# Routing of a mixture of experts, three quarters of it moved into the attention before it

## The chip, the cores and the metric

The kernel runs on one core of a Trainium2 chip. The metric is device time of the whole kernel in microseconds: 2772.19 is the median of three runs of the kernel before (2767.14 to 2773.80). The kernel drives five engines with programs of their own: TensorE (matmuls), VectorE, ScalarE, GpSimd and SyncE, which issues DMAs. They meet through semaphores only.

## What is computed

The reference runs two layers on 8 sequences of 512 tokens of width 128. Layer 0 is a rotary attention with 16 heads of width 8, followed by a block that holds a second attention and a mixture of experts. This block is what the change touches:

```python
xn = _rmsnorm(x, gamma1)
...
attn_out = ctx @ o_w + o_b + xn                 # second attention, 16 heads of width 64, causal
an = _rmsnorm(attn_out, gamma2)
shared = gelu(an @ sh_w1 + sh_b1) @ sh_w2 + sh_b2
aff = softmax(an @ router_w + router_b)         # 31 experts
topv, topi = top_k(aff, 3)
gates = sum(one_hot(topi) * topv)
h = gelu(einsum('bsd,edh->besh', an, re_w1) + re_b1)
routed = einsum('bse,besh,ehd->bsd', gates, h, re_w2) + einsum('bse,ed->bsd', gates, re_b2)
return shared + routed + an + attn_out
```

Layer 1 (a delta-rule mixer with its gates, and a second mixture with 8 experts) follows and is the same in both kernels.

## The kernel before

The kernel is a sequence of stages (`program`, L3172): `prepare`, `attn0`, `attn1` (the second attention), `route`, `experts0`, `join0`, and then layer 1. Each stage is a block with one hand-written program per engine. A stage ends when all engines have reached its end (`Signals.close`), so nothing of the next one starts earlier.

**`attn1`** (L792) works through 64 pairs of heads (`n`, 8 pairs for each of 8 sequences), each in three steps (`g = 3n + k`). A step takes one or two query blocks from `BLOCKS`. TensorE computes scores two steps ahead (L913, L918), VectorE takes their maxima (L1010), ScalarE the exponentials (L1105), GpSimd scales by the reciprocal of the sum (L1077), TensorE transposes (L931), ScalarE and VectorE copy (L1118, L1024), and once a pair TensorE multiplies by the values (L945) into the bank `Y`, from which VectorE writes `cx` (`biased`, L1031). Score banks are two, so scores of step g wait for the exponentials of g - 2. Beside this, TensorE projects queries and keys of pair n + 2 (L887) and values (L902) into the bank `X`, VectorE turns them by the rotary tables (`rotate`, L999 to L1003) and GpSimd adds the two products (`rotated`, L1070). After the eighth pair of a sequence TensorE multiplies by the output weights (`output`, L955) into `Y`, and VectorE adds the result to `acc` (`add`, L1036). All orders are written out by hand in the loops over g. SyncE meanwhile loads the constants of routing (`rc`) and clears `x0`, the table of the experts' rows in memory (31 regions of 4096 rows), 62 pieces of 1 MB in the order of memory, some ahead of each sequence's load.

**`route`** (L1145) takes the 32 blocks of 128 tokens in four rounds of eight (two sequences). In a round ScalarE sums squares (L1317) and takes a root (L1323), VectorE writes the norm `an` (`normed`, L1207) and adds it to `acc` (L1213), TensorE transposes it (L1362) and multiplies by the router's weights (L1370), VectorE subtracts the maximum (`logits`), ScalarE takes the exponential, VectorE picks three experts one after the other (`choose`, L1225 to L1241), TensorE counts ranks within each expert (L1385, L1387), VectorE turns them into slots (`place`, L1253 to L1259), and GpSimd scatters each block three times to its slots in `x0`, by 24 indirect DMAs (L1191). Between these stands the shared expert: hidden layer (L1378, gelu L1345), gate products (L1244 to L1248) and their transposes (L1394, copied by L1353), output (L1402, L1403), and its sum (`shared`, L1265). After the last round `plan` (L1269 to L1294) works out which expert owns which tile. The ranks of a round go on from `offs`, the counts of the rounds before it.

**`experts0`** (L1410) loads tiles of 256 rows from `x0` (L1437) at places that `plan` wrote.

## Time and profile before

| | us |
|---|---|
| median of three runs | 2772.19 |
| lowest and highest | 2767.14, 2773.80 |
| the profiled execution | 2774.31 |
| its span, first to last instruction | 2772.7 |
| the second attention, in the span | 488 to 1284 |
| routing, in the span | 1285 to 1456 |
| the experts of layer 0 | 1456 to 1574 |

Over the span TensorE is busy 73%, VectorE 66%, ScalarE 42%, GpSimd 36%, at a mean granted TensorE clock of 0.81 of full speed. These are averages over stages with different limits, so the timeline and the stretches of the two stages have to be read apart. In the rows below, L12 is line 12 of the kernel before, `DVE` is VectorE, `ACT` ScalarE, `POOL` GpSimd, `PE` TensorE, `PEld` its weight loads and `SPq` the queue of SyncE. A row that ends in a bracket gives the idle time of the engine just before it and what ended it. Names lose their buffer numbers: `a_nmax` is any of the four.

### The profile page before, as it was taken

How to read it: one execution, taken by the hardware profiler on the slowest of the kernel's cores; microseconds unless marked ns; L12 is line 12 of the kernel's file. 1: busy time of each engine (PE TensorE's matmuls, PEld its weight loads, DVE VectorE, ACT ScalarE, POOL GpSimd, SP SyncE). 2: the span in 40 equal slices, each digit the busy share in tenths (PEclk: the TensorE clock that was granted, in tenths of full speed). 3: DMA queues.
4: the chain of work that ended last, by engine and by line, in shares of the span. 5: the costliest groups of instructions: out<-in, count | busy, mean ns of one | idle time of the engine just before them, and what ended most of it. 6: DMA issues, size and time to landing. Idle time of an engine off the chain costs nothing. (4 is left out here: it accounts for less than half of the span.)

```text
span 2772.7 us, 45103 instructions
## 1 busy us (share of the span) xinstructions
PE 2030.8 (73%) x15997; PEld 1323.3 (48%) x15997; DVE 1824.4 (66%) x3684; ACT 1176.1 (42%) x2565; POOL 998.3 (36%) x1227
## 2 busy tenths in 40 slices
PE   5388888799999999996738623764346648759990
PEld 3244444365665666564527523432234425448880
DVE  8788887567677777774625353897967649933334
ACT  3366656456556555654302232441122226523330
POOL 4612120455556555651763474000000016733330
PEclk8699999899999999997558855885565657869995
DMA  3311220952244130000118642234233121225543
GB/s 113 101 36 35 37 42 7 241 186 99 74 156 156 62 111 5 1 1 1 47 45 256 210 98 74 68 94 160 76 103 89 45 49 36 51 81 182 183 151 95
DMA packets 208744, 253.30 MB, mean 91 GB/s; under 512 B 80134, under 2 KB 185770, under 8 KB 207178
## 3 DMA queue, kind: packets, MB, share of 16 engines
q1 hardware_dynamic: 173834, 201.69, 24.8%
q0 software_dynamic: 15008, 34.31, 4.2%
q10 hardware_dynamic: 19680, 14.42, 1.7%
q8 instruction: 130, 2.13, 0.3%
q14 instruction: 92, 0.75, 0.1%
HBM read 193.03 MB, written 125.41 MB: 115 GB/s over the span
## 5 line engine op out<-in xcount | busy, mean ns | idle before, releaser
L1105 ACT ACTIVATE a_p<-a_s_ps,a_nmax 128x512 f32<-128x512 f32 (+3 forms) x512 | 267.5, 534 | 87.2 <-DVE a_nmax L1010 87.2
L1077 POOL TENSOR_SCALAR a_p<-a_p,a_rden 128x512 f32<-128x512 f32 (+3 forms) x512 | 262.7, 532 | 9.9 <-DVE a_rden L1017 9.8
L696 DVE TENSOR_REDUCE a_shift<-a_s_ps 128x2 f32<-128x1024 f32 (+3 forms) x256 | 202.2, 820 | 52.7 <-PE a_s_ps L603 50.8
L1010 DVE TENSOR_REDUCE a_nmax<-a_s_ps 128x2 f32<-128x1024 f32 (+3 forms) x256 | 203.3, 815 | 19.9 <-PE a_s_ps L918 19.3
L1118 ACT COPY a_e<-a_pt_ps 128x1024 f32<-128x1024 f32 (+2 forms) x192 | 153.7, 800 | 145.6 <-PE a_pt_ps L931 90.4
L761 ACT ACTIVATE a_e<-a_s_ps 128x1024 f32<-128x1024 f32 (+1 forms) x192 | 166.0, 884 | 108.2 <-PE a_s_ps L603 108.1
L931 PEld LDWEIGHTS a_pt_ps<-ident,a_p 128*128 128x128 f32 x1280 | 146.4, 141 | 112.7 <-issue 70.3
L913 PE MATMUL a_s_ps<-a_kT,a_qT 64*128 64x512 f32 (+3 forms) x1024 | 190.6, 468 | 7.2 <-ACT a_p L1105 2.6
L931 PE MATMUL a_pt_ps<-ident,a_p 128*128 128x128 f32 x1280 | 172.9, 274 | 6.7 <-ACT a_e L1118 6.7
L3141 DVE TENSOR_TENSOR f_act<-f_silu,f_gu 128x256 f32<-128x256 f32 x156 | 65.8, 422 | 168.8 <-ACT f_silu L3120 168.6
L1070 POOL TENSOR_TENSOR a_qT<-a_t 128x512 f32<-128x512 f32 x64 | 81.3, 1270 | 228.0 <-DVE a_t L1003 228.0
L945 PE MATMUL a_y_ps<-a_e,a_v 128*64 128x512 f32 (+3 forms) x1024 | 154.8, 445 | 1.3 <-ACT a_e L1118 1.3
L887 PE MATMUL a_x_ps<-a_xT,a_w 128*128 128x512 f32 x256 | 146.8, 656 | 7.2 <-DMA a_xT<-xfT_d 4.8
L3019 POOL DMA_INDIRECT y_d<-f_yr,f_xr x78 | 74.7, 957 | 181.3 <-DVE f_yr L3134 169.4
L1070 POOL TENSOR_TENSOR a_kT<-a_t 128x512 f32<-128x512 f32 x64 | 81.0, 1266 | 135.2 <-DVE a_t L1003 135.2
L3120 ACT ACTIVATE f_silu<-f_gu 128x256 f32<-128x256 f32 x156 | 59.8, 383 | 155.5 <-PE f_gu L3083 154.5
L1191 POOL DMA_INDIRECT x_d<-r_an,r_slot x96 | 95.0, 989 | 82.7 <-DVE r_slot L1259 53.8
L603 PE MATMUL a_s_ps<-halfb 64*128 64x128 bf16 x2048 | 123.8, 224 | 0.0
L913 PEld LDWEIGHTS a_s_ps<-a_kT,a_qT 64*128 64x128 f32 x1024 | 84.7, 186 | 61.0 <-issue 44.5
L2230 POOL MEMSET c_inv<- 128x4096 f32 x1 | 3.5, 3511 | 305.3 <-POOLq L82 305.3
L1105 ACT ACTIVATION_READ_ACCUMULATOR a_p<-a_s_ps,a_nmax 128x1 f32 x512 | 106.8, 209 | 0.0
L603 PEld LDWEIGHTS a_s_ps<-halfb 64*128 64x128 bf16 x2048 | 92.5, 99 | 27.7 <-issue 3.4
(503 smaller groups left out, 5035.9 us busy)
## 6 DMA issues: line engine op xcount, KB each, us to landing
f_w<-in_wgud SPq DMA_DIRECT2D x39, 768.0 KB, 4.3
l_band<-in_fir_long SPq DMA_DIRECT2D x16, 768.0 KB, 4.1
x_w<-in_w POOLq DMA_DIRECT2D x78, 128.5 KB, 3.8
x_xr<-x_d SPq DMA_DIRECT2D x78, 128.0 KB, 3.8
y_d<-x_yr ACTq DMA_DIRECT2D x78, 128.0 KB, 3.8
parts_d<-p_parts SPq DMA_DIRECT2D x16, 384.0 KB, 2.5
a_qs<-parts_d SPq DMA_DIRECT2D x96, 64.0 KB
a_ks<-parts_d SPq DMA_DIRECT2D x96, 64.0 KB
```

The costliest lines, as they stand in the source:

```text
L603: last = nc.tensor.matmul(out[:, h, at:at + P], st["halfb"][hh, 0, z, :], st["halfb"][hh, kind, z, :], start=False, stop=z == 1, skip_grou ...
L696: last = nc.vector.tensor_reduce(shift[n % 2][:, i, :], bank_of("q", g)[:, :, c:c + (i + 1) * P], AX.X, ALU.max, negate=True)
L761: nc.scalar.activation(e[n % 4][:, :, at:at + w], bank_of("k", g)[:, :, 0:w], ACT.Exp, scale=scale)\
L887: nc.tensor.matmul(X[:, :], w[:, k, c * P:(c + 1) * P], xT[b % 2][:, :], start=True, stop=True)\
L913: nc.tensor.matmul(out[:, h, c:c + width(i)], qT[s][hh, i * P:(i + 1) * P], kT[s][hh, 0:width(i)], start=(at == 0), stop=False, skip_group ...
L931: last = nc.tensor.transpose(pt_ps[:, h, at], p[g % 4][:, h, at], st["ident"][:, :])
L945: last = nc.tensor.matmul(Y[hh, j * P:S], v_[s][:, j, at:at + D1], e[n % 2][:, h, j, j * P:S], start=(j == 0), stop=(j == NB - 1), skip_gr ...
L1010: last = nc.vector.tensor_reduce(nmax[g % 4][:, 2 * at:2 * at + 2], s_ps[g % 2][:, :, c:c + width(i)], AX.X, ALU.max, negate=True)
L1070: nc.gpsimd.tensor_tensor(dst[:, :], t1[c][:, :], t2[c][:, :], ALU.add).then_inc(rot_ready, 1)
L1077: last = nc.gpsimd.tensor_scalar(piece, piece, rden[g % 4][:, 2 * at + h:2 * at + h + 1], 1.0, ALU.mult, ALU.mult)
L1105: last = nc.scalar.activation(p[g % 4][:, h, c:c + width(i)], s_ps[g % 2][:, h, c:c + width(i)], ACT.Exp, bias=nmax[g % 4][:, col], accum_ ...
L1118: last = nc.scalar.copy(e[n % 2][:, :, 0:i + 1, i * P:(i + 1) * P], pt_ps[:, :, c:c + width(i)].rearrange("p h (j q) -> p h j q", q=P))
```

## The change

Rounds 0 to 2 of routing (the first six sequences) move from `route` into `attn1`, cut into small pieces. Round r begins at pair 18 + 16 r, when its two sequences have been summed, and its pieces stand at 14 consecutive pairs (m = 0 to 13), at most a few instructions at each of the three steps of a pair: squares and root on ScalarE, norm, choices and slots on VectorE, transposes, logits and ranks on TensorE. TensorE's pieces write the bank `Y`, which they share with the values and the output; `y_read` hands it back. The scatters of rounds 0 and 1 stand on GpSimd at the six pairs from m = 14 on, two after the scaling of steps 0 and 1. The 24 scatters of round 2 stay in `route`, at its start.

`route` keeps the last round's norm, logits, choices, ranks, slots and scatters, and the shared expert with its gate products for all four rounds. The norm `an` now lies in the buffer `hsT`, which is written only later. The clears are half as large and go by row range: the first 1024 rows of all 31 regions, which is as far as a rank of round 0 can reach, before the third sequence's load, and so on.

```diff
+GROUP = 2 * NB
+EARLY = 3
-ZROWS = 2048
+ZROWS = GROUP * P
...
+        FIRST = 2 * NPAIR + 2
+        USES = (3, 4, 5, 7, 12)
...
-            cleared = 0
+            def clear(c):
+                row = c % NE * REGION + c // NE * ZROWS
+                sp.dma_start(d["x0"][row:row + ZROWS, :].rearrange("(p i) c -> p (i c)", p=P), d["zeros0"])\
+                    .then_inc(x0_cleared, 16)
+            for c in range(NE):
+                clear(c)
             for b in range(2, B):
-                upto = chunks * (b - 1) // (B - 2)
-                for c in range(cleared, upto):
-                    sp.dma_start(d["x0"][c * ZROWS:(c + 1) * ZROWS, :].rearrange("(p i) c -> p (i c)", p=P), d["zeros0"])\
-                        .then_inc(x0_cleared, 16)
-                cleared = upto
+                for c in range(NE + (chunks - NE) * (b - 2) // (B - 2), NE + (chunks - NE) * (b - 1) // (B - 2)):
+                    clear(c)
                 sp.wait_ge(qk_done, 2 * NPAIR * (b - 1))
                 load_x(b)
...
+                after(pe, y_read, uses(n))
...
+            def routing(n):
+                r, m = routed(n)
+                if m not in USES:
+                    return
+                pe.wait_ge(cx_ready, n)
+                if m in (3, 5):
+                    pe.wait_ge(an_ready, r + 1)
+                    for t in range(NB):
+                        last = nc.tensor.transpose(Y[:, t * P:(t + 1) * P], an[:, r * GROUP + (m - 3) * 2 + t, :],
+                                                   st["ident"][:, :])
+                    last.then_inc(anT_done, 1)
+                elif m in (4, 7):
+                    pe.wait_ge(route_in, 16 * len(rc))
+                    pe.wait_ge(y_read, uses(n - 1))
+                    for t in range(NB):
+                        last = nc.tensor.matmul(Y[:, t * NE:(t + 1) * NE], anT[:, t * P:(t + 1) * P], rc["wr"][:, :],
+                                                start=True, stop=True)
+                    last.then_inc(lg_done, 1)
+                else:
+                    pe.wait_ge(both_ready, r + 1)
+                    nc.tensor.matmul(Y[:, 0:GROUP * NE], below_b[:, :], both[:, :, :].rearrange("p t e -> p (t e)"),
+                                     start=True, stop=False, skip_group_check=True)
+                    for i in range(GROUP):
+                        last = nc.tensor.matmul(Y[:, (i + 1) * NE:(GROUP + 1) * NE].rearrange("p (t e) -> p t e", e=NE),
+                                                ones_b[:, :], bc(both[:, i, :], GROUP - i), start=False,
+                                                stop=i == GROUP - 1, skip_group_check=True)
+                    last.then_inc(rank_done, 1)
...
+            def routing(n, k):
+                r, m = routed(n)
+                tiles = slice(r * GROUP, (r + 1) * GROUP)
...
+                elif (m, k) in ((1, 2), (2, 0)):
+                    if m == 1:
+                        v.wait_ge(rms_ready, r + 1)
+                        step(nc.vector.reciprocal(rr[:, :], rms[:, :]))
+                    for t in range((m - 1) * NB, m * NB):
+                        last = nc.vector.scalar_tensor_tensor(out=an[:, r * GROUP + t, :], in0=st["acc"][:, r * GROUP + t, :],
+                                                              scalar=rr[:, t:t + 1], in1=rc["gamma"][:, :],
+                                                              op0=ALU.mult, op1=ALU.mult)
+                    if m == 2:
+                        last.then_inc(an_ready, 1)
+                elif m == 2:
+                    v.wait_ge(an_ready, r + 1)
+                    some = slice(r * GROUP + (k - 1) * NB, r * GROUP + k * NB)
+                    step(nc.vector.tensor_tensor(st["acc"][:, some, :], st["acc"][:, some, :], an[:, some, :], ALU.add))
+                elif (m, k) in ((4, 2), (7, 2)):
+                    half = m // 7
+                    v.wait_ge(lg_done, 2 * r + half + 1)
+                    nc.vector.tensor_tensor(lg[:, half * NB:(half + 1) * NB, :],
+                                            Y[:, 0:NB * NE].rearrange("p (t e) -> p t e", e=NE),
+                                            bc(rc["rb"][:, :], NB), ALU.add).then_inc(y_read, 1)
+                elif (m, k) == (8, 0):
+                    v.wait_ge(y_read, uses(n))
+                    step(nc.vector.tensor_reduce(top[:, :], lg[:, :, :], AX.X, ALU.max))
+                    nc.vector.tensor_tensor(lg[:, :, :], lg[:, :, :], bc(top[:, :], NE, 2), ALU.subtract).then_inc(lg_ready, 1)
+                elif (m, k) == (8, 2):
+                    v.wait_ge(ex_ready, r + 1)
+                    step(nc.vector.tensor_reduce(dsum[:, :], lg[:, :, :], AX.X, ALU.add))
+                    step(nc.vector.reciprocal(rec[:, :], dsum[:, :]))
+                    step(nc.vector.tensor_tensor(lg[:, :, :], lg[:, :, :], bc(rec[:, :], NE, 2), ALU.mult))
+                elif m in (9, 10, 11):
+                    c = m - 9
+                    vmax = gate[:, c, tiles]
+                    if k == 0:
+                        step(nc.vector.tensor_reduce(vmax, lg[:, :, :], AX.X, ALU.max))
+                        step(nc.vector.tensor_tensor(eq[:, :, :], lg[:, :, :], bc(vmax, NE, 2), ALU.is_equal))
+                    elif k == 1:
+                        step(nc.vector.tensor_tensor(key[:, :, :], eq[:, :, :], bc(rc["down"][:, :], GROUP), ALU.mult))
+                        step(nc.vector.tensor_reduce(kmax[:, :], key[:, :, :], AX.X, ALU.max))
+                    else:
+                        step(nc.vector.tensor_tensor(hot[:, c, tiles, :], key[:, :, :], bc(kmax[:, :], NE, 2), ALU.is_equal))
+                        if c < TOPK - 1:
+                            step(nc.vector.scalar_tensor_tensor(out=lg[:, :, :], in0=hot[:, c, tiles, :], scalar=-4.0,
+                                                                in1=lg[:, :, :], op0=ALU.mult, op1=ALU.add))
+                elif (m, k) == (12, 0):
+                    step(nc.vector.tensor_tensor(eq[:, :, :], hot[:, 0, tiles, :], hot[:, 1, tiles, :], ALU.add))
+                    nc.vector.tensor_tensor(both[:, :, :], eq[:, :, :], hot[:, 2, tiles, :], ALU.add).then_inc(both_ready, 1)
+                elif (m, k) == (12, 2):
+                    v.wait_ge(rank_done, r + 1)
+                    step(nc.vector.tensor_tensor(key[:, :, :], Y[:, 0:GROUP * NE].rearrange("p (t e) -> p t e", e=NE),
+                                                 bc(rc["offs"][:, :], GROUP), ALU.add))
+                    nc.vector.tensor_tensor(rc["offs"][:, :], rc["offs"][:, :], Y[:, GROUP * NE:(GROUP + 1) * NE], ALU.add)\
+                        .then_inc(y_read, 1)
+                elif m == 13:
+                    if k == 0:
+                        v.wait_ge(y_read, uses(n))
+                    step(nc.vector.tensor_tensor(eq[:, :, :], key[:, :, :], hot[:, k, tiles, :], ALU.mult))
+                    step(nc.vector.tensor_reduce(st["slotf"][:, k, tiles], eq[:, :, :], AX.X, ALU.add))
+                    if k == 2:
+                        nc.vector.tensor_copy(st["slot0"][:, :, tiles], st["slotf"][:, :, tiles]).then_inc(slot_ready, 1)
...
                     add(n // NPAIR - 1)
+                if k == 0 and n < n_pairs:
+                    routing(n, 0)
                 if g + 2 < steps:
                     maxima(g + 2)
+                if k and n < n_pairs:
+                    routing(n, k)
...
+            def scatter(n, k):
+                r, m = divmod(n - (FIRST + 14), 2 * NPAIR)
+                if k == 2 or n < FIRST + 14 or m >= GROUP * TOPK // 4:
+                    return
+                if m == 0 and k == 0:
+                    gp.wait_ge(slot_ready, r + 1)
+                    gp.wait_ge(x0_cleared, 16 * NE * (r + 1))
+                for i in range(4 * m + 2 * k, 4 * m + 2 * k + 2):
+                    t, c = r * GROUP + i // TOPK, i % TOPK
+                    nc.gpsimd.indirect_dma_start(
+                        out=d["x0"], out_offset=bass.IndirectOffsetOnAxis(ap=st["slot0"][:, c, t:t + 1], axis=0),
+                        in_=an[:, t, :], in_offset=None).then_inc(spread, 16)
...
                 scale(g)
+                scatter(n, k)
...
+            def routing(n, k):
+                r, m = routed(n)
+                if m == 0 and k < 2:
+                    if k == 0:
+                        a.wait_ge(acc_ready, 2 * r + 2)
+                        after(a, ms_ready, r)
+                    for t in range(k * NB, (k + 1) * NB):
+                        last = nc.scalar.activation(an[:, r * GROUP + t, :], st["acc"][:, r * GROUP + t, :], ACT.Square,
+                                                    accum_out=ssq[:, t:t + 1])
+                    if k == 1:
+                        last.then_inc(ssq_ready, 1)
+                elif (m, k) == (1, 1):
+                    a.wait_ge(ms_ready, r + 1)
+                    nc.scalar.activation(rms[:, :], ms[:, :], ACT.Sqrt).then_inc(rms_ready, 1)
+                elif (m, k) in ((3, 2), (5, 2)):
+                    a.wait_ge(anT_done, 2 * r + (m - 3) // 2 + 1)
+                    after(a, lg_done, 2 * r + (m - 3) // 2)
+                    nc.scalar.copy(anT[:, :], Y[:, :]).then_inc(y_read, 1)
+                elif (m, k) == (8, 1):
+                    a.wait_ge(lg_ready, r + 1)
+                    nc.scalar.activation(lg[:, :, :], lg[:, :, :], ACT.Exp).then_inc(ex_ready, 1)
...
-            for b in range(rounds):
-                gp.wait_ge(slot_ready, b + 1)
+            for b in range(EARLY - 1, rounds):
+                after(gp, slot_ready, b - last_round + 1)
...
-            normed(0)
+            normed(last_round)
+            gated(0)
+            logits(last_round)
+            choose(last_round)
+            place(last_round)
             for b in range(rounds):
-                logits(b)
                 if b + 1 < rounds:
-                    normed(b + 1)
-                if b:
-                    shared(b - 1)
-                choose(b)
-                place(b)
-            shared(rounds - 1)
+                    gated(b + 1)
+                shared(b)
             plan()
...
+            pe.wait_ge(an_ready, 1)
+            turn(0, last_round)
+            pe.wait_ge(anT_ready, 1)
+            for t in range(G):
+                tokens = anT[:, t // NB, t % NB * P:(t % NB + 1) * P]
+                last = nc.tensor.matmul(lg_ps[:, t * NE:(t + 1) * NE], tokens, wr[:, :], start=True, stop=True)
+            last.then_inc(lg_done, 1)
+            turn(1, 0)
+            for b in range(rounds):
+                pe.wait_ge(anT_ready, b + 2)
+                for i in range(2):
+                    after(pe, h_ready, 2 * b + i)
+                    nc.tensor.matmul(sh_ps[:, :], ws[:, 0:P], anT[:, i, :], start=True, stop=True).then_inc(sh_done, 1)
+                if b + 1 < rounds:
+                    turn(b + 2, b + 1)
+                if b == 0:
+                    ranks()
```

On VectorE, in the attention, one and a half steps of a pair stood like this (maximum `a_nmax`, rotation `a_sw` and `a_t`, `cx` from the values):

```order
L1024 COPY a_e<-a_pt_ps 128x2x128
L1010 TENSOR_REDUCE a_nmax<-a_s_ps 128x2
L999 STREAM_SHUFFLE a_sw<-a_x_ps 128x512
L1000 SCALAR_TENSOR_TENSOR a_t<-a_x_ps,a_w,a_cosq 128x512
L1003 SCALAR_TENSOR_TENSOR a_t<-a_sw,a_w,a_sinq 128x512
L1017 RECIPROCAL a_rden<-a_den 128x4
L1010 TENSOR_REDUCE a_nmax<-a_s_ps 128x2
L1031 TENSOR_SCALAR a_cx<-a_y_ps,a_wo 128x512
```

and in a pair that makes a first choice (the tenth pair of a round, m = 9) like this (`a_lg` the affinities, `gate` their maximum, `a_eq` and `a_key` the marks):

```order
L1082 COPY a_e<-a_pt_ps 128x2x128
L1142 TENSOR_REDUCE gate<-a_lg 128x8
L1143 TENSOR_TENSOR a_eq<-a_lg,gate 128x248
L1068 TENSOR_REDUCE a_nmax<-a_s_ps 128x2
L1057 STREAM_SHUFFLE a_sw<-a_x_ps 128x512
L1058 SCALAR_TENSOR_TENSOR a_t<-a_x_ps,a_w,a_cosq 128x512
L1061 SCALAR_TENSOR_TENSOR a_t<-a_sw,a_w,a_sinq 128x512
L1075 RECIPROCAL a_rden<-a_den 128x4
L1068 TENSOR_REDUCE a_nmax<-a_s_ps 128x2
L1145 TENSOR_TENSOR a_key<-a_eq,rc_down 128x248
L1146 TENSOR_REDUCE a_kmax<-a_key 128x8
L1089 TENSOR_SCALAR a_cx<-a_y_ps,a_wo 128x512
```

Two instructions now stand ahead of a step's maximum and two between the next maximum and `cx`; the rest of the order is the same.

On GpSimd, in the attention, the order was scaling of steps 2 and 0, sum of the queries, scaling of step 1, sum of the keys:

```order
L1070 TENSOR_TENSOR a_kT<-a_t 128x512
L1077 TENSOR_SCALAR a_p<-a_p,a_rden 128x256 x2
L1077 TENSOR_SCALAR a_p<-a_p,a_rden 128x512 x2
L1070 TENSOR_TENSOR a_qT<-a_t 128x512
L1077 TENSOR_SCALAR a_p<-a_p,a_rden 128x384 x2
```

and is in the first six pairs after a round's slots (`x_d` is the table `x0`):

```order
L1205 TENSOR_TENSOR a_kT<-a_t 128x512
L1212 TENSOR_SCALAR a_p<-a_p,a_rden 128x256 x2
L1212 TENSOR_SCALAR a_p<-a_p,a_rden 128x512 x2
L1226 DMA x_d<-hsT,slot 126976x128 x2
L1205 TENSOR_TENSOR a_qT<-a_t 128x512
L1212 TENSOR_SCALAR a_p<-a_p,a_rden 128x384 x2
L1212 TENSOR_SCALAR a_p<-a_p,a_rden 128x128 x2
```

Two scatters stand ahead of each sum of a rotation.

On TensorE, in `route`, the piece between two output products (shared hidden layer, next norm's transposes, logits, ranks by width):

```order
L1378 MATMUL r_sh_ps<-r_anT,rc_ws 128x512 x2
L1362 MATMUL r_anT_ps<-ident,r_an 128x128 x8
L1370 MATMUL r_lg_ps<-rc_wr,r_anT 128x31 x8
L1385 MATMUL r_rank_ps<-r_both,r_below_b 128x248
L1387 MATMUL r_rank_ps<-r_both,r_ones_b 128x248
L1387 MATMUL r_rank_ps<-r_both,r_ones_b 128x217
L1387 MATMUL r_rank_ps<-r_both,r_ones_b 128x186
L1387 MATMUL r_rank_ps<-r_both,r_ones_b 128x155
L1387 MATMUL r_rank_ps<-r_both,r_ones_b 128x124
L1387 MATMUL r_rank_ps<-r_both,r_ones_b 128x93
L1387 MATMUL r_rank_ps<-r_both,r_ones_b 128x62
L1387 MATMUL r_rank_ps<-r_both,r_ones_b 128x31
```

is in the second round now:

```order
L1551 MATMUL r_sh_ps<-r_anT,rc_ws 128x512 x2
L1526 MATMUL r_anT_ps<-ident,hsT 128x128 x8
L1559 MATMUL r_gT_ps<-ident,r_gates 32x128 x8
L1567 MATMUL r_out_ps<-rc_ws,r_hsh 128x128
L1568 MATMUL r_out_ps<-rc_b2x,r_gT 128x128
```

Logits and ranks are gone from between the hidden layer and the gate transposes; the output products follow at once.

## Rows read from the trace of the kernel before

**Rows 1.** Stretches: length, each engine's busy us (instructions), granted clock, DMA share, GB/s.

```profile
560.00:570.00 10.00, 9.92 (x67) 5.36 (x68) 8.07 (x16) 6.17 (x19) 5.56 (x9) 1.00 0.02 7
...
900.00:1000.00 100.00, 99.42 (x701) 61.84 (x700) 69.20 (x139) 58.51 (x165) 55.26 (x85) 1.00 0.36 119
...
1350.00:1380.00 30.00, 23.03 (x80) 14.97 (x79) 20.80 (x55) 8.44 (x12) 22.73 (x24) 0.56 0.16 50
```

**Rows 2.** Timeline of one pair in the attention: start us, us, engine, instructions [idle before].

```profile
1200.53 1.04 PE L931 MATMUL a_pt_ps<-ident,a_p 128*128 128x128 f32 x8
...
1201.49 1.14 PE L913 MATMUL a_s_ps<-a_kT,a_qT 64*128 64x384 f32 x8
...
1202.84 1.29 DVE L1010 TENSOR_REDUCE a_nmax<-a_s_ps 128x2 f32<-128x768 f32 x2
...
1204.09 2.26 POOL L1077 TENSOR_SCALAR a_p<-a_p,a_rden 128x256 f32<-128x256 f32 x4
...
1206.78 0.23 ACT L1105 ACTIVATION_READ_ACCUMULATOR a_p<-a_s_ps,a_nmax 128x1 f32 x1
...
1207.15 1.13 PE L913 MATMUL a_s_ps<-a_kT,a_qT 64*128 64x512 f32 x4
...
1210.72 0.75 DVE L1031 TENSOR_SCALAR a_cx<-a_y_ps,a_wo 128x512 f32<-128x512 f32 x1 [0.96 <-PE a_y_ps L945]
...
1212.53 1.14 PE L913 MATMUL a_s_ps<-a_kT,a_qT 64*128 64x384 f32 x8
```

**Rows 3.** Timeline from the attention's last sum to the experts' first load.

```profile
1283.48 0.69 DVE L1036 TENSOR_TENSOR acc<-acc,a_y_ps 128x512 f32<-128x512 f32 x1 [7.57 <-PE a_y_ps L955]
...
1285.12 0.31 ACT L1317 ACTIVATE r_sq<-acc 128x128 f32<-128x128 f32 x1 [13.98 <-PEq L82]
...
1298.47 0.42 DVE L1218 TENSOR_TENSOR r_lg<-r_lg_ps,rc_rb 128x248 f32<-128x248 f32 x1 [5.67 <-PE r_lg_ps L1370]
...
1305.50 0.41 DVE L1225 TENSOR_REDUCE r_den<-r_ex 128x8 f32<-128x248 f32 x1
...
1315.39 1.15 PE L1387 MATMUL r_rank_ps<-r_both,r_ones_b 128*128 128x248 bf16 x8
...
1320.31 0.18 DVE L1259 CAST r_slot<-slotf 128x24 uint32<-128x24 f32 x1
...
1418.58 0.79 PE L1403 MATMUL r_out_ps<-rc_b2x,r_gT 32*128 32x128 f32 x2
...
1425.24 0.22 DVE L1294 CAST base<-r_lg_ps 1x78 int32<-1x78 f32 x1
...
1443.75 0.96 POOL L1191 DMA_INDIRECT x_d<-r_an,r_slot  x1 [0.30 <-issue]
...
1455.86 3.69 SPq L1437 DMA_DIRECT2D x_xr<-x_d  x4
```

**Rows 4.** Timeline of TensorE alone in routing.

```profile
1320.06 0.49 PE L1402 MATMUL r_out_ps<-rc_ws,r_hsh 128*128 128x128 f32 x2 [1.14 <-ACT r_gT L1353]
...
1336.86 2.08 PE L1378 MATMUL r_sh_ps<-r_anT,rc_ws 128*128 128x512 f32 x2 [0.78 <-ACT r_hsh L1345]
...
1371.32 1.97 PE L1370 MATMUL r_lg_ps<-rc_wr,r_anT 128*128 128x31 f32 x16 [1.16 <-ACT r_anT L1330]
...
1385.68 0.77 PE L1402 MATMUL r_out_ps<-rc_ws,r_hsh 128*128 128x128 f32 x2 [0.87 <-DVE acc L1265]
...
1390.72 0.79 PE L1403 MATMUL r_out_ps<-rc_b2x,r_gT 32*128 32x128 f32 x2
```

**Rows 5.** Groups by line in routing: busy us, mean ns of one, idle before.

```profile
L1191 POOL DMA_INDIRECT x_d<-r_an,r_slot x96 | 95.0, 989 | 82.7 <-DVE r_slot L1259 53.8 <-issue 29.0
```

**Rows 6.** Two lines of the gate stage on VectorE, one on GpSimd: min/median/max ns.

```profile
L2822 DVE TENSOR_TENSOR g_on<-g_o,g_rrt x8: 693/1102/1105, 2321.0 to 2455.9; 128x512 f32<-128x512 f32 x8
...
L2823 DVE TENSOR_TENSOR g_on<-g_on,g_nw x8: 692/1636/1641, 2322.2 to 2456.6; 128x512 f32<-128x512 f32 x8
...
L2742 POOL TENSOR_TENSOR g_o<-g_o,g_term x24: 1261/1589/1607, 2301.7 to 2452.5; 128x512 f32<-128x512 f32 x24
```

More of the change, by code:

```diff
@@ L832, in width, with routed, uses @@
             return (i + 1) * P
+        def routed(n):
+            r, m = divmod(n - FIRST, 2 * NPAIR)
+            return (r, m) if n >= FIRST and r < EARLY else (0, -1)
+        def uses(n):
+            return sum(FIRST + r * 2 * NPAIR + m <= n for r in range(EARLY) for m in USES)
         @block.sync
@@ L983, in _ @@
                         output(n // NPAIR - 1)
+                    if n < n_pairs:
+                        routing(n)
                 if 1 <= g <= steps:
@@ L1091, in _ @@
                     rotated(n + 2, 1)
+            gp.wait_ge(spread, 16 * TOPK * GROUP * (EARLY - 1))
         @block.scalar
@@ L1142, in _ @@
                     copy_v(n + NB)
+                if n < n_pairs:
+                    routing(n, k)
 def route(nc, d, st):
-    G = 2 * NB
+    G = GROUP
     rounds = NT // G
     N1 = NE + 1
+    last_round = rounds - 1
     with ExitStack() as ctx:
@@ L1193, in _ @@
                             in_=an[:, t, :], in_offset=None).then_inc(spread, 16)
-            gp.wait_ge(spread, 16 * TOPK * NT)
+            gp.wait_ge(spread, 16 * TOPK * G * (rounds - EARLY + 1))
         @block.vector
@@ L1227, in choose @@
                 step(nc.vector.tensor_tensor(rem[:, :, :], ex[:, :, :], bc(rden[:, :], NE, 2), ALU.mult))
-                after(v, gT_done, b)
                 for k in range(TOPK):
@@ L1241, in choose, with gated @@
                 nc.vector.tensor_tensor(both[:, :, :], pair[:, :, :], h2, ALU.add).then_inc(both_ready, 1)
+            def gated(b):
+                h0, h1, h2 = (st["hot0"][:, k, blocks(b), :] for k in range(TOPK))
+                after(v, gT_done, b)
                 g = gates[:, :, 0:NE]
@@ L1345, in _ @@
                     nc.scalar.activation(hsh[:, i, :], sh_ps[:, :], ACT.Gelu, bias=ws[:, 2 * P:2 * P + 1]).then_inc(h_ready, 1)
-                if b + 1 < rounds:
-                    turned(b + 1)
-                if b + 2 < rounds:
-                    squares(b + 2)
                 a.wait_ge(gT_done, b + 1)
@@ L1357, in _, with turn @@
         def _(pe):
-            def turn(b):
-                pe.wait_ge(an_ready, b + 1)
-                after(pe, anT_ready, b)
+            def turn(i, b):
+                after(pe, anT_ready, i)
                 for t in range(G):
@@ L1363, in turn, with ranks @@
                 last.then_inc(anT_done, 1)
-            def logits(b):
-                pe.wait_ge(anT_ready, b + 1)
-                after(pe, lg_ready, b)
-                for t in range(G):
-                    tokens = anT[:, t // NB, t % NB * P:(t % NB + 1) * P]
-                    last = nc.tensor.matmul(lg_ps[:, t * NE:(t + 1) * NE], tokens, wr[:, :], start=True, stop=True)
-                last.then_inc(lg_done, 1)
-            turn(0)
-            logits(0)
-            for b in range(rounds):
-                for i in range(2):
-                    after(pe, h_ready, 2 * b + i)
-                    nc.tensor.matmul(sh_ps[:, :], ws[:, 0:P], anT[:, i, :], start=True, stop=True).then_inc(sh_done, 1)
-                if b + 1 < rounds:
-                    turn(b + 1)
-                    logits(b + 1)
-                pe.wait_ge(both_ready, b + 1)
-                after(pe, slot_ready, b)
+            def ranks():
+                pe.wait_ge(both_ready, 1)
                 flat = both[:, :, :].rearrange("p t e -> p (t e)")
```

76 lines of the change are left out of this document (44 added, 32 removed).

## The prediction

> **What bounds the kernel now.** I read the busy times stretch by stretch first, because the change touches two stages with different limits. In the second attention TensorE is busy 99.42 of 100 us at a granted clock of 1.00, VectorE 69.20, GpSimd 55.26 [rows 1]: every microsecond of TensorE work put there shows, and the other engines have room on average only. In routing TensorE is busy 23.03 of 30 us at a clock of 0.56 and VectorE 20.80 [rows 1]: no engine is full, so this is a chain.
>
> The timeline of one pair of heads in the attention tells how much room there is. A pair lasts 1212.53 - 1201.49 = 11.04 us. The scores at 1201.49 are followed at once by the maxima on VectorE (1202.84 to 1204.13) and the exponentials on ScalarE (their last record ends at 1207.01), and the scores at 1207.15 want the buffer freed by these [rows 2]. That edge has about 0.1 us of slack: whatever makes VectorE late for this maximum stops TensorE. VectorE's own gaps are (100 - 69.20) x 11.04/100 = 3.4 us a pair, an output's wait of some 7 us every eighth pair included; I use 2.9 for a pair without one (3.4 less a good half of 7/8). One of them is the 0.96 us before L1031.
>
> In routing, the timeline shows the first slots at 1320.49, the last shared output at 1419.4, the plan's last cast at 1425.46, the last scatter issued at 1443.75, and the first load of the experts at 1455.86 [rows 3]. So the end is set by the scatters: four rounds, each released by its own choices, 24 scatters each. The stage lasts 1455.9 - 1285.1 = 170.8 us.
>
> **Routing after the change.** Only the last round's norm, logits, choices and ranks are left here, in the place of the first. Its logits are there at 1298.5 as before [rows 3]. What stood between (the next round's norm) is gone, so the choices start at about 1300.2 and not at 1305.5; they take 9.7 us to the ranks (1305.50 to 1315.2), the ranks 1.3 and the slots 3.4: slots at about 1315 in place of 1320.5. GpSimd starts with the third round's 24 scatters at 1285.5. A scatter costs (95.0 + 29.0)/96 = 1.29 us [rows 5], so 48 of them end at 1285.5 + 62 = 1347.5, and have landed by 1351. The scatters are no longer the end.
>
> What is late next is the shared expert, whose four rounds now follow each other on TensorE. One round at the 1.2 GHz level: first hidden matmul with its wait for the gelu 2.08 + 0.78, the second 1.9, eight transposes 2.1 (twice the 1.04 of rows 2), eight gate transposes 1.9, the wait for their copy 1.14, two output halves of 5.8 (1385.68 to 1391.5) with 0.87 between them [rows 4]: 22.3 us. The first round's outputs end near 1327 (ranks until 1311.4, then 1.9 + 1.14 + 5.8 + 0.87 + 5.8). Two rounds of 22.3 and a last one without the transposes, 20.2, lead to 1392; the plan takes 6.1 more (1419.4 to 1425.5, rows 3), 1398. The granted clock lifts it somewhat: before, two short stretches ran at the 2.4 GHz level (the 0.49 us matmuls at 1320.06, the 1.97 us logits at 1371.32, rows 4); as much again is worth 3 us. After the last instruction of the attention the next stage began 1.0 us later (1284.17 to 1285.12, rows 3), while behind the last scatter it took 11 us. With the scatters long landed I take 1 to 2 us: experts begin at about 1396. **Minus 60 us.** Bounds: minus 48, if all of it runs at 1.2 GHz and the 10 us gap stays; minus 85, if all runs at 2.4 GHz (round 13.4 us, end 1371).
>
> **TensorE work put into the attention.** A round brings eight transposes (1.04 us for eight at this clock, rows 2), eight logit matmuls (1.97 us, rows 4) and nine rank matmuls (1.3 us at the lower clock, so 0.7): 3.7 us, for three rounds 11.2. They come as 15 groups, each with a weight load of some 0.16 us ahead that nothing covers: 2.4. **Plus 14 us**, bounds 11 and 21 (each group also waits half a microsecond for the bank that it shares with the values).
>
> **VectorE work put into the attention.** A round of routing costs VectorE 20.80 x 28.8/30 = 20 us (28.8 between rank groups); without gate products (2.1) and output sums (1.4), which stay, 16.5, and with the small gaps of a chain of dependent steps about 18. Over 14 pairs the average of 1.3 us fits into 2.9, but it isn't spread evenly: the pairs that choose hold six steps of 0.45 us, 2.7 us.
>
> Then there is a price that the attention of before never paid. Beside GpSimd's tensor work, VectorE's L2822 took 1.10 us where the shortest took 0.69, and L2823 1.64 against 0.69 [rows 6]: both read two tiles from SBUF, and took 0.41 and 0.95 us longer, while GpSimd's L2742 went from 1.26 to 1.59. In the attention the only such instruction is the second product of a rotation, for which GpSimd itself waits. The new steps stand where GpSimd scales: after the maxima at 1204.13 it works from 1204.09 to 1206.35, in pieces of 0.46 to 0.69 us [rows 2]. About 28 of a round's VectorE instructions read two tiles. I take 0.38 us each, near the lower row, since these pieces are half as long as L2742. The Trainium skill, page "SBUF — State Buffer", section "Who interferes with whom", says that a VectorE instruction with two SBUF inputs contends with a GpSimd instruction that reads SBUF. By that rule the trace agrees in gate stage rows; for scaling pieces no row shows it yet. Scatters don't count in this: beside a busy VectorE they took 0.99 us on average [rows 5], against 0.95 to 0.96 in the undisturbed tail [rows 3].
>
> Excess over the 2.9 us, pair by pair of a round: norm 2.3 + 6 x 0.38, 1.7 over; first and second choice 2.7 + 4 x 0.38, 1.3 over each; third 0.5; slots 2.8 + 3 x 0.38, 1.0; the others together 1.1: 6.9 us, for three rounds **plus 21 us**, all of it on TensorE by the edge with 0.1 us. Bounds: 0 (the gaps take everything) and 3 x (18 + 28 x 0.38) = 86 (they take nothing).
>
> **Scatters and clears in the attention.** GpSimd has 55.26% of 11.04 = 6.1 us a pair; four scatters add 5.2, 11.3 against 11.04. Twelve pairs at 0.26: **plus 3 us**, bounds 0 and 12. What is queued behind a scatter is a rotation's sum or a scaling, wanted by TensorE only 1.4 us later or more. ScalarE's copies, squares and two table loads a round sit in its 40% of idle time; I cost them at nothing, and up to 2 us a round if they delay the exponentials. The clears move the same bytes in halves, but 46 halves (24 MB) instead of ten whole pieces (10.5) stand ahead of the third sequence's load. The ten, with the fills, were issued from about 500 and done by 560 us (DMA share 0.02, rows 1); 2.3 times 60 us ends by 640. The load is released after 560 and wanted nine pairs, 99 us, later. Nothing.
>
> **Sum.** The profiled execution took 2774.3 us, 2772.7 of them span; 2774.3 - 60 + 14 + 21 + 3 = 2752. It lay 2.1 us above the median of the runs, so I forecast 2750 us.
>
> **The rivals.** (a) *The gaps take VectorE's work*: new steps are two at a time, at places where VectorE waited; against it speaks the edge without slack. Then -60 + 14 + 3: 2729. (b) *TensorE's clock rises in routing*, since its rounds now follow each other. For it: in the attention, where TensorE is full, the clock is 1.00. Against: a steady round of before had it busy 23 of 30 us at 0.56 [rows 1], and the halves from 1385.68, back to back, ran at the lower level throughout [rows 4]. Then -85 + 38: 2725, and with (a) 2704. (c) *The other side*: each two-input step of VectorE waits for GpSimd as long as L2823 did, 0.95 us. 3 x 28 x 0.95 = 80 us of VectorE time on top of 54, of which gaps of 14 x 3 x 2.9 = 122 us hide little, since they lie elsewhere in the pair; with half of the 134 shown, +14 + 67 + 12, less 48: 2817. It decides from an addition of 60 us to the attention on, that is 43 of stalls, or 1 us in each of the 42 routing pairs. (d) *It does not shorten routing as said*, because the gap before the experts and the lower clock both stay: 2774 - 48 + 38 - 2 = 2762.
>
> **How the numbers follow.** About 0.3% (8 us) is what a measurement tells from no change. Forecast 0.45, (a) 0.17, (b) 0.13, (c) 0.12, (d) 0.13. The forecast's own spread puts a tenth of it within 0.3%, (d) half: same 0.11. Faster 0.77, slower 0.12. Range 2710 to 2778: it leaves out (a) with (b) below and (c) above.
>
> **What would show it.** Right: in the attention the pairs of the norm, the first two choices and the slots last 12 to 13 us, those with TensorE groups 11.6 to 12.3, the first 18 stay at 11.04; VectorE's two-tile steps take 0.7 to 0.8 us in place of 0.42; the experts' first load comes about 110 us after routing's first instruction, with the last scatter 40 us earlier, and the plan last. Wrong: two-tile steps at 0.42 (a), rounds of the shared expert of 14 us (b), choosing pairs over 14 us (c), routing over 120 us (d).

## The result and the profile after

The changed kernel took 2728.07 us (median of 4 runs, 2725.97 to 2732.72), the kernel before 2771.98 beside it: a ratio of 0.9846, interval 0.9833 to 0.9858. The forecast was 2750. The direction and the range held; the gain is 44 us where 22 were forecast.

The timeline of the changed kernel from the attention's last sum to the experts' first load answers to [rows 3]:

```profile
1307.78 0.69 DVE L1094 TENSOR_TENSOR acc<-acc,a_y_ps 128x512 f32<-128x512 f32 x1 [7.57 <-PE a_y_ps L982]
1309.52 0.31 ACT L1501 ACTIVATE r_sq<-acc 128x128 f32<-128x128 f32 x1 [14.05 <-PEq L84]
...
1338.98 0.17 DVE L1437 CAST slot<-slotf 128x24 uint32<-128x24 f32 x1
...
1349.53 2.08 PE L1551 MATMUL r_sh_ps<-r_anT,rc_ws 128*128 128x512 f32 x2
...
1369.99 2.08 PE L1551 MATMUL r_sh_ps<-r_anT,rc_ws 128*128 128x512 f32 x2
...
1370.34 0.95 POOL L1367 DMA_INDIRECT x_d<-hsT,slot  x1 [0.30 <-issue]
...
1410.84 0.69 DVE L1443 TENSOR_TENSOR acc<-acc,r_out_ps 128x512 f32<-128x512 f32 x1 [6.01 <-PE r_out_ps L1568]
...
1416.62 0.22 DVE L1472 CAST base<-r_lg_ps 1x78 int32<-1x78 f32 x1
1418.67 20.81 SPq L1602 DMA_DIRECT2D x_xr<-x_d  x19
```

The attention ends 24.3 us later (1283.48 there). Routing takes 1418.67 - 1309.52 = 109.15 us in place of 170.74: 61.6 less. The last scatter is issued at 1370.34, 73 us earlier; the plan is the end, and the first load follows its cast by 2.05 us and not by 30. From that load to the end of the span it was 2772.7 - 1455.86 = 1316.8 us and is 2727.4 - 1418.67 = 1308.7, 8.1 less. Together with 0.1 between the stages: -45.3, the difference of the spans.

In the attention the start of the write to `cx` (L1089 now) marks a pair. Read pair by pair, those without routing last 11.04 us as before. The pair of each round in which ScalarE begins the squares lasts 11.38 to 11.44. Those with a TensorE piece grow by 0.49 (four transposes), 0.65 (four logits) and 0.78 (ranks), 3.06 a round; the softmax pair by 0.64; the first two choices by 0.2 each, the third shrinks by 0.2; the slots' pair doesn't change. The norm's two pairs grow by 1.69 and -0.58 in the first round, but by 4.0 and 1.0 in the second, where scatters stand beside them. Groups by line on VectorE, attention of the changed kernel (busy us, mean ns):

```profile
L1114 DVE SCALAR_TENSOR_TENSOR hsT<-acc,a_rr,rc_gamma 128x128 f32<-128x128 f32 x24 | 13.2, 608 | 0.1
L1122 DVE TENSOR_TENSOR acc<-acc,hsT 128x512 f32<-128x512 f32 x6 | 6.8, 1127 | 0.0
L1145 DVE TENSOR_TENSOR a_key<-a_eq,rc_down 128x248 f32<-128x248 f32 x9 | 4.6, 512 | 0.0
...
L1143 DVE TENSOR_TENSOR a_eq<-a_lg,gate 128x248 f32<-128x248 f32 x9 | 3.7, 416 | 0.3
...
L1150 DVE SCALAR_TENSOR_TENSOR a_lg<-hot,a_lg 128x248 f32<-128x248 f32 x6 | 3.4, 574 | 0.2
```

The steps of a choice take 0.40 to 0.57 us, not the 0.8 that I had put on those with two tiles. They do stand beside GpSimd's scaling, as I had said. Timeline of a first choice's last step and a second choice's second:

```profile
852.04 2.84 POOL L1212 TENSOR_SCALAR a_p<-a_p,a_rden 128x256 f32<-128x256 f32 x4
...
852.44 0.57 DVE L1150 SCALAR_TENSOR_TENSOR a_lg<-hot,a_lg 128x248 f32<-128x248 f32 x1
...
853.91 0.42 DVE L1143 TENSOR_TENSOR a_eq<-a_lg,gate 128x248 f32<-128x248 f32 x1
```

It is GpSimd that takes longer there: 2.84 us for four pieces that took 2.26 in [rows 2]. The norm's steps, 0.35 us on average in the routing of the kernel before, take 0.61. Why is seen in the third round, timeline of the norm's first pair:

```profile
1144.22 0.75 DVE L1089 TENSOR_SCALAR a_cx<-a_y_ps,a_wo 128x512 f32<-128x512 f32 x1 [0.94 <-PE a_y_ps L972]
...
1148.81 3.04 DVE L1114 SCALAR_TENSOR_TENSOR hsT<-acc,a_rr,rc_gamma 128x128 f32<-128x128 f32 x4
...
1148.96 1.28 POOL L1205 TENSOR_TENSOR a_kT<-a_t 128x512 f32<-128x512 f32 x1
...
1151.84 0.40 DVE L1082 COPY a_e<-a_pt_ps 128x256 f32<-128x256 f32 x1
...
1153.30 1.09 PE L957 MATMUL a_pt_ps<-ident,a_p 128*128 128x128 f32 x4 [2.26 <-ACT a_e L1269]
...
1154.31 2.08 PE L939 MATMUL a_s_ps<-a_kT,a_qT 64*128 64x512 f32 x4
...
1158.89 0.75 DVE L1089 TENSOR_SCALAR a_cx<-a_y_ps,a_wo 128x512 f32<-128x512 f32 x1 [0.39 <-DVE acc L1122]
```

Four norm steps take 3.04 us because GpSimd, held up by two scatters, makes its sum of the keys (1148.96) just beside them; one of them took 2.03. The copy at 1151.84 is late, ScalarE's copy behind it too, and TensorE idles 2.26 us. After that the scores at 1154.31 take 2.08 us in place of the 1.13 of [rows 2]: TensorE's clock is at its lower level (granted 0.50 from 1154.40 to 1156.00). The pair lasts 14.67 us.

### The profile page after: what moved, and what is told of

The parts are those of the page before. It is cut to its first block and busy times, and to the rows that moved or that the text cites. A ratio compares the mean times of both kernels' runs of the same rounds, so it can differ in the third digit from the quotient of the medians.

```text
span 2727.4 us, 45333 instructions
## 1 busy us (share of the span) xinstructions
PE 2026.2 (74%) x16029; PEld 1318.2 (48%) x16029; DVE 1834.0 (67%) x3692; ACT 1178.4 (43%) x2570; POOL 1011.7 (37%) x1227
## 5 line engine op out<-in xcount | busy, mean ns | idle before, releaser
L1212 POOL TENSOR_SCALAR a_p<-a_p,a_rden 128x512 f32<-128x512 f32 (+3 forms) x512 | 274.4, 552 | 13.8 <-DVE a_rden L1075 12.9
L1068 DVE TENSOR_REDUCE a_nmax<-a_s_ps 128x2 f32<-128x1024 f32 (+3 forms) x256 | 203.1, 814 | 12.9 <-PE a_s_ps L944 12.2
L972 PEld LDWEIGHTS a_y_ps<-a_e,a_v 128*64 128x64 f32 x1024 | 68.7, 138 | 78.3 <-issue 61.3
```

Source lines behind the costliest of these rows:

```text
L972: last = nc.tensor.matmul(Y[hh, j * P:S], v_[s][:, j, at:at + D1], e[n % 2][:, h, j, j * P:S], start=(j == 0), stop=(j == NB - 1), skip_gr ...
L1068: last = nc.vector.tensor_reduce(nmax[g % 4][:, 2 * at:2 * at + 2], s_ps[g % 2][:, :, c:c + width(i)], AX.X, ALU.max, negate=True)
L1212: last = nc.gpsimd.tensor_scalar(piece, piece, rden[g % 4][:, 2 * at + h:2 * at + h + 1], 1.0, ALU.mult, ALU.mult)
```

## Experiments

Each is one edit to the kernel named, and all but e9 are one execution. Parts are compared by stage and by pair, since pairs without the edit repeat to 0.03 us between executions. Excepted are the last three of the stage and the norm's two pairs where scatters stand beside them (14.3 to 15.0 and 12.0 to 12.3 us in the changed kernel, e3, e5 and e6).

**Scatters around the norm** (e1).

```diff
+        LATE = (0, 1, 2, 5, 6, 7)
-                if k == 2 or n < FIRST + 14 or m >= GROUP * TOPK // 4:
+                if k == 2 or n < FIRST + 14 or m not in LATE:
                     return
+                m = LATE.index(m)
```

> The changed kernel, with the scatters of rounds 0 and 1 two pairs of the norm later: they stand at the pairs m = 14, 15 and at m = 0, 3, 4, 5 of the next round, in place of 14, 15, 0, 1, 2, 3; the norm's pairs m = 1 and 2 hold none. Theory G (a step of VectorE costs only where it comes to lie beside a GpSimd instruction): the scatters push the sum of a rotation behind them until it lies beside the norm's steps, which then take up to 2.03 us in place of 0.34. Without scatters there, the pairs m = 1 and 2 of rounds 1 and 2 (15.0 and 12.0, 14.7 and 12.0 us) fall to those of round 0 (12.7 and 10.5), which is 7.5 us less; the pairs m = 4 and 5 grow by at most 0.4 each. Attention about 7 us shorter. Rival S (GpSimd is overfull with four scatters a pair, as in the prediction's term of 3 us): the price moves along with the scatters, and the attention stays within 1.5 us of 808.

2717.35 us. The same pair of the second round and TensorE's wait in it (timeline; 15.0 us and about 2.2 in the changed kernel):

```profile
943.72 0.75 DVE L1090 TENSOR_SCALAR a_cx<-a_y_ps,a_wo 128x512 f32<-128x512 f32 x1 [0.94 <-PE a_y_ps L973]
...
948.31 1.44 DVE L1115 SCALAR_TENSOR_TENSOR hsT<-acc,a_rr,rc_gamma 128x128 f32<-128x128 f32 x4
...
951.20 0.63 PE L958 MATMUL a_pt_ps<-ident,a_p 128*128 128x128 f32 x4 [0.67 <-ACT a_e L1271]
...
956.45 0.75 DVE L1090 TENSOR_SCALAR a_cx<-a_y_ps,a_wo 128x512 f32<-128x512 f32 x1
```

12.73 us, and 10.46 for the next, in both rounds those of the first; the pairs that now hold the scatters do not grow. Rival S falls: a scatter is free there, unless it pushes GpSimd's sum beside VectorE's steps. The norm's pairs give 7.4 of the 10.7 us; routing is 2.8 shorter in this execution, with an unchanged program (104.9 to 109.2 us in the six runs that have it).

**The norm with one input** (e2): gamma left out in the first six sequences.

```diff
-nc.vector.scalar_tensor_tensor(out=an[...], in0=acc[...], scalar=rr[:, t:t + 1], in1=rc["gamma"][:, :], ...)
+nc.vector.tensor_scalar(an[...], acc[...], rr[:, t:t + 1], 1.0, ALU.mult, ALU.mult)
```

> The changed kernel, with the norm in the attention without its weights gamma (left out for the first six sequences), so that its 24 steps read one large tile from SBUF and not two. Theory G: the steps no longer wait for GpSimd. All 24 take about 0.3 to 0.4 us (now up to 2.03); the pair m = 1 falls from 15.0 and 14.7 us in rounds 1 and 2 to about 13, and from 12.7 in round 0 to about 12; m = 2 of rounds 1 and 2 stays near 12.0, since the addition to the sum still reads two tiles. Attention 4 to 6 us shorter. Rival T (the pair is long because ScalarE loads two tables of 1.28 us there and the exponentials come late): the pairs stay within 0.3 us.

2728.86 us. Both fail. The pair fell to 12.2 us in the first round (12.7) and 13.6 in the third; the 14.5 of the second lies within what it shows without this edit. And this one-input step waits as well (line on VectorE in the second round: min/median/max ns):

```profile
L1114 DVE TENSOR_SCALAR hsT<-acc,a_rr x8: 272/346/1931, 949.7 to 953.9; 128x128 f32<-128x128 f32 x8
```

1.93 us beside the sum, 0.27 alone. The Trainium skill, page "SBUF — State Buffer", section "Who interferes with whom", says that `tensor_scalar` can enter a mode that takes both of VectorE's port pairs and then excludes GpSimd; the run agrees, and so did not test what I meant it to. What ScalarE's table loads cost the pair is not separated.

**Six steps of a choice at one place** (e3: ahead of the first maximum of a pair; e5: the second; e6: the third; the change has two ahead of the first, two behind the second, two behind the third).

```diff
-                    if k == 0:
+                    if k == 2:      # e6; 0 in e3, 1 in e5: all six steps, called ahead of maxima(g + 2)
...
-                    elif k == 1:
...
-                    else:
```

> The changed kernel, with the six steps of a choice (m = 9, 10, 11) not two at each of the three steps of a pair, but all six ahead of the first maximum of the pair. Theory G with gaps by place: the gap ahead of that maximum takes about the 0.85 us that stand there now, the other four steps (1.8 us) make the maximum late: the nine pairs grow from 11.2, 11.2, 10.8 to about 13, 13, 12.2 us, the attention by 12 to 16 us. Rival P (the prediction's model: a pair has 2.9 us of gaps on VectorE, wherever a step stands in it): six steps of 0.45 us are 2.7, the pairs stay at 11.2, the attention within 2 us.

> The changed kernel, with the six steps of a choice (m = 9, 10, 11) all ahead of the second of a pair's three maxima (step k = 1), the one whose exponentials free the bank for a 384 and 128 wide step. Theory M (the slack belongs to one edge, not to the pair): the tight edge found in the trace of the kernel before is that of the third maximum, so here the steps cost as little as ahead of the first one: the three pairs and the one before them together within 1 us of what they are in the changed kernel (45.0 us a round), the attention within 3 us. Theory P (2.9 us of gaps in a pair, wherever): the same, within 1 us a round. Theory Z (the edge without slack stands for all three maxima, the prediction's use of it): 1.8 us a pair, the attention 16 us longer.

> The changed kernel, with the six steps of a choice all ahead of the third of a pair's maxima (step k = 2), the one that follows at once on its scores and whose exponentials are followed at once by the next scores. Theory M (only this edge has no slack): about 2.5 us more in each of the nine pairs, less where TensorE has other work to do meanwhile; the attention 12 to 22 us longer. Theory P (2.9 us of gaps in a pair, wherever a step stands): the pairs stay near 11.2 us, the attention within 3 us.

2729.5, 2740.3 and 2768.0 us. Softmax pair and three choices together, first round: 45.0 us in the changed kernel, 45.5, 49.3 and 59.7 here. No single theory holds. Ahead of the first maximum there is room for all six (P); ahead of the second they cost 4.3 a round, nearest to Z's 5.4 (TensorE waits 1.3 to 1.6 us for the bank that the rotation behind them reads); ahead of the third 14.7, more than even M said. In e5 and e6 one of the six also lies beside GpSimd's sum and takes 1.21 us (0.42 in e3), so 0.8 us a pair there is this wait and not the place. A pair of e6, timeline:

```profile
859.48 0.75 DVE L1089 TENSOR_SCALAR a_cx<-a_y_ps,a_wo 128x512 f32<-128x512 f32 x1 [1.09 <-PE a_y_ps L972]
...
862.55 0.39 DVE L1142 TENSOR_REDUCE gate<-a_lg 128x8 f32<-128x248 f32 x1
...
862.98 1.21 DVE L1143 TENSOR_TENSOR a_eq<-a_lg,gate 128x248 f32<-128x248 f32 x1
...
866.18 1.29 DVE L1068 TENSOR_REDUCE a_nmax<-a_s_ps 128x2 f32<-128x768 f32 x2
...
869.56 0.63 PE L957 MATMUL a_pt_ps<-ident,a_p 128*128 128x128 f32 x4 [3.27 <-ACT a_e L1268]
...
875.48 0.75 DVE L1089 TENSOR_SCALAR a_cx<-a_y_ps,a_wo 128x512 f32<-128x512 f32 x1 [2.01 <-PE a_y_ps L972]
```

And its last third as a stretch (columns as in [rows 1]):

```profile
870.00:875.23 5.23, 5.15 (x26) 2.07 (x24) 1.71 (x3) 3.08 (x11) 3.08 (x5) 0.67 0.01 2
```

The six steps begin at 862.55; one, beside the sum, took 1.21 us; the maximum came 3.6 us later, at 866.18, TensorE idled 3.27 us, and then the clock fell: 0.67 over this stretch. So the edge without slack is real, and the change does not touch it: it puts nothing right ahead of that maximum, and what it puts behind the second stands ahead of `cx`, which waited for TensorE anyway (0.96 us in [rows 2]).

**All scatters in routing** (e4).

```diff
-                scatter(n, k)
-            gp.wait_ge(spread, 16 * TOPK * GROUP * (EARLY - 1))
...
-            for b in range(EARLY - 1, rounds):
+            for b in range(rounds):
```

> The changed kernel, with all 96 scatters in the routing stage and none in the attention. Theory G: the attention loses what the scatters cost there by the trace, 0.4 + 2.3 + 1.6 us in round 1's pairs and 0.4 + 1.9 + 1.6 in round 2's, about 8 us. In routing 96 scatters at 1.27 us are 121.5 us from its start, and behind the last one the experts' first load comes 10 to 12 us later, as in the kernel before: the stage takes about 133 us in place of 109, the kernel is about 16 us slower. Rival S (3 us for the scatters in the attention): attention 3 us shorter. Rival E (the gap before the experts does not belong to the scatters): the stage takes about 124 us, the kernel is 7 us slower.

2746.79 us. Timeline, last scatter and first load:

```profile
1423.22 0.96 POOL L1365 DMA_INDIRECT x_d<-hsT,slot  x1 [0.30 <-issue]
1435.35 1.48 SPq L1600 DMA_DIRECT2D x_xr<-x_d  x2
```

Routing takes 133.6 us, the load comes 12.1 us behind the last scatter, and the attention's pairs with the norm are those of e1: as theory G had it. Only the 0.4 us that G put ahead of the norm's two pairs stays (pairs of 11.43 and 11.44 us without any scatter). There TensorE waits for a copy of ScalarE that stands behind four squares, 0.32 us in the changed kernel. The kernel is 18.7 us slower than the changed one (16 expected).

**TensorE's clock in routing** (e7, e8, on the kernel of e1): e7, then e8:

```diff
+            def fill(count):
+                for _ in range(count):
+                    nc.tensor.transpose(rank_ps[:, 0:P], st["ident"][:, :], st["ident"][:, :])
...
+                fill(4)
                 pe.wait_ge(gT_ready, b + 1)
                 for i in range(2):
+                    if i:
+                        fill(3)
```

```diff
-        gT = sb("gT", [N1, 2, S])
+        gT = sb("gT", [P, 2, S])
+        b2f = sb("b2f", [P, P])          # zeros, then b2x in the first rows; gT zero below
-nc.tensor.matmul(out_ps[:, cols], gT[:, i, cols], b2x[:, :], start=False, stop=True)
+nc.tensor.matmul(out_ps[:, cols], gT[:, i, cols], b2f[:, :], start=False, stop=True)
```

> The kernel of the scatters around the norm, and in routing TensorE gets matmuls without use (transposes of the identity into the bank of the ranks, which nobody reads any more) in front of its waits in the shared expert: three before the second hidden matmul, four before the output, three between the output's halves. Theory C (the granted clock of routing follows TensorE's own gaps of 0.8 to 1.1 us, so without them it rises to the upper level): a round of the shared expert takes 13 us or less in place of 20.5, the routing stage 84 to 90 us in place of 105. Theory D (it does not depend on these gaps): a round takes 20.5 + 1.4 = 21.9 us, the stage 109 to 111.

> The kernel of the scatters around the norm, and the second matmul of each output block in routing (gates by the experts' second biases) is given 128 rows in place of 32, the others filled with zeros: the same columns, the same result. Theory H (the outputs' narrow matmuls are what the upper level of the clock ends on, since in the trace of the changed kernel it ends three times in the middle of an output): rounds of the shared expert come down from 20.5 us to 13 to 17, the routing stage from 105 us to 84 to 95. Theory D (the clock does not depend on it): rounds of 20.5 us; the stage 105 to 107, with up to 1.5 us for clearing the added rows.

2715.1 and 2687.9 us. About one round of the shared expert as a stretch, first in the changed kernel:

```profile
1349.00:1370.00 21.00, 18.14 (x55) 11.20 (x55) 3.31 (x7) 3.39 (x6) 16.12 (x17) 0.58 0.16 54
```

In e7:

```profile
1343.00:1361.00 18.00, 17.05 (x65) 11.08 (x64) 3.57 (x8) 3.39 (x6) 13.73 (x15) 0.69 0.15 52
```

In e8:

```profile
1339.00:1351.00 12.00, 8.89 (x57) 6.18 (x55) 3.97 (x8) 3.59 (x7) 9.12 (x10) 1.00 0.15 53
```

These rounds take 20.5, 17.4 and 10.67 us at granted clocks of 0.58, 0.69 and 1.00 (1.2 GHz is 0.50, 2.4 GHz 1.00). Filling the waits gave little: the next round of e7 takes 18.5 us, and without fillings such rounds take 18.4 to 20.5 from run to run. The filled rows gave more than theory H asked, with the waits still there, but not by the clock alone. Inside an output half of the changed kernel, at the lower level:

```profile
1364.90:1369.90 5.00, 5.00 (x15) 3.49 (x14) 0.00 (x0) 0.00 (x0) 3.78 (x5) 0.50 0.15 52
```

And inside one with filled rows, at the same level (in e10, below):

```profile
1377.50:1380.40 2.90, 2.90 (x16) 2.90 (x15) 1.07 (x4) 1.16 (x2) 2.05 (x3) 0.50 0.14 45
```

At one and the same clock the 16 matmuls of a half take 5.8 us with 32-row ones among them and 3.8 with all rows filled; at 1.00 it is 3.5 (e7) and 2.1 (e8). So the rows alone give 2.8 to 4.1 us of a round's 9.8, and the clock the rest. Routing lasts 102.1 us in e7 and 73.3 in e8, where scatters and plan end it together.

**Timed again** (e9, the kernel of e8).

> The kernel with the scatters around the norm and the full-height outputs once more, timed in five rounds against the kernel before. From the single run (2687.9 us) and the parts by stage (attention 7 us, routing 36 us shorter than in the changed kernel): 2686 to 2691 us, a ratio of 0.969 to 0.972 to the kernel before.

2688.81 us (2686.66 to 2690.19), ratio 0.9705, interval 0.9692 to 0.9718: faster than both kernels.

**The same outputs in the kernel before** (e10).

> The kernel before, with the second matmul of each output block in routing on 128 rows, as in the full-height kernel, and nothing else. Theory B (in the kernel before the end of routing is set by the 96 scatters from the first slots on, so TensorE's clock is worth nothing there; only the change made TensorE the end and the clock worth 30 us): the granted clock rises in the outputs as it did there, and still the stage stays within 3 us of 170 and the kernel within 5 us of 2771. Rival R (each round's slots wait for TensorE's work of the round before, so shorter rounds bring all scatters forward): the stage 15 to 30 us shorter.

2768.35 us. The stretch from 1340 to 1370 us in e10:

```profile
1340.00:1370.00 30.00, 15.85 (x92) 12.47 (x91) 22.87 (x59) 9.93 (x25) 23.16 (x22) 0.76 0.15 48
```

And in the kernel before:

```profile
1340.00:1370.00 30.00, 24.33 (x81) 16.42 (x79) 20.39 (x54) 10.30 (x27) 22.99 (x24) 0.50 0.16 53
```

The clock goes from 0.50 to 0.76, TensorE's work from 24.33 to 15.85 us (by clock and rows together), and routing still takes 172.2 us. Theory B.

**The kernel before, again** (e11).

> The kernel before, unchanged, profiled a second time. In its first profile all that follows routing took 1314.9 us from the experts on; in the changed kernel and in eight kernels made of it 1306 to 1310. Theory V (which stretches of the lower clock fall into these unchanged stages differs from one execution to the next): 1306 to 1312 here. Rival W (the change makes the experts or what follows faster by 8 us): 1314 to 1316 again.

2775.01 us; 1315.6 us from the experts' first to the last instruction: theory V's number fails. But e10, with routing as long as before, has 1304.8, so W's cause does not stand either. The experts as a stretch, first in the kernel before:

```profile
1456.00:1574.00 118.00, 99.87 (x624) 87.66 (x624) 66.88 (x168) 36.95 (x78) 41.92 (x78) 0.93 0.85 260
```

Then in e10:

```profile
1460.00:1575.00 115.00, 96.07 (x624) 84.36 (x624) 66.98 (x168) 37.01 (x78) 41.91 (x78) 0.96 0.88 269
```

And in the changed kernel:

```profile
1419.00:1533.00 114.00, 95.96 (x624) 85.23 (x624) 66.96 (x168) 37.02 (x78) 41.92 (x78) 0.95 0.88 270
```

They last 121.3, 116.7 and 116.7 us (from their first load to the next stage's), at 0.93, 0.96 and 0.95: some 4 of the 8 us are time at the lower clock here. Why the kernel before has more of it in both profiles stays open, and so do the other 4.

## Why the sign was right and the size half

| term | forecast | measured |
|---|---|---|
| routing | -60 | -61.6 |
| TensorE's pieces in the attention | +14 | +9.2 |
| VectorE's work in it | +21 | +5.8 |
| scatters in it | +3 | +7.4 |
| rest of the attention | 0 | +1.9 |
| all after routing | 0 | -8.1 |

*Routing* came out as worked: slots 29.5 us after its start (30), the plan last, rounds of 20.5 (22.3; the upper level of the clock showed a little more often), the gap 2 us. Rival (d) fell.

*VectorE's work* is the step that failed: rival (a) was nearer. (That its 2729 us is met so closely is luck: it owes 8 us to the last row.) I had taken the edge without slack for all three maxima of a pair and let every microsecond over 2.9 through; e3, e5 and e6 show that each place has its own room, and that the change uses only places that have it. And I put 0.38 us on each two-tile step beside the scaling; the choices lie beside it and pay 0 to 0.16 (a few other steps there up to 0.4), while GpSimd's pieces get longer. Beside GpSimd's sum a step pays up to 1.7 us, more than the 0.95 of [rows 6]. So rival (c)'s wait is real, but in the changed kernel only four two-tile steps pay so much (1.84 to 2.03 us), all where scatters had delayed the sum. The figures for VectorE and scatters are sums of pairs: (1.69 - 0.58 + 0.84) x 3, which holds whatever ScalarE's table loads cost in them, and what e1 takes from the norm's pairs, 3.85 and 3.52. The attention's rest is what then remains of 24.3: 1.1 in the three pairs with the first squares, which I had costed at nothing, 1.9 less in the last pairs, and 2.7 ahead of the first write to `cx` (535.47 in place of 532.80; the runs with this attention show 531.8 to 536.7).

*The scatters* cost 7.4 us, but not for the reason given: GpSimd is not overfull; it comes late with a sum, beside the norm.

*TensorE's pieces*: mis-sized. Four logits cost 0.65 us where I had half of 1.97 and 0.16 for a weight load.

*The clock* in routing: rival (b) did not happen. The second halves run back to back at the lower level, like those of [rows 4]. The first halves of three rounds begin at the upper one and lose it on the way, without a wait of TensorE (timeline of the changed kernel):

```profile
1360.64 0.49 PE L1567 MATMUL r_out_ps<-rc_ws,r_hsh 128*128 128x128 f32 x2
1361.06 0.79 PE L1568 MATMUL r_out_ps<-rc_b2x,r_gT 32*128 32x128 f32 x2
```

Half of these matmuls fill 32 rows. With 128 filled, e8 and e9 ran whole rounds at the upper level, but e10 only some outputs; what decides there is not shown. And my bound for the upper level, rounds of 13.4 us, lacks what the rows give at any clock: e8 took 10.67.

*After routing*, 8 us that no part of the change explains. It is not one odd execution: both profiles of the kernel before have these stages long, and the medians differ by 43.9 us, nearly the 45.1 of the profiled runs.

## What to carry to other kernels

Slack belongs to a place in an engine's order, not to the engine: before pricing work put into gaps, follow each instruction behind it to the one that TensorE waits for. Price a VectorE step by what GpSimd does at that moment, and look what a new GpSimd instruction pushes into whom. When a stage's end moves to another engine, what was worthless there (here the outputs' matmuls and their clock, 30 us) is what to look at next.
